# Differential attention with a gated FFN: exponentials kept in SBUF, maxima around the combination, gate product on VectorE, FFN at steps 22 to 25

## What was changed

Five things change. The exponential of the second map and the combined map are written to a buffer in SBUF (`pp`, three parts) and no longer over the scores in PSUM, so the scores of step n + 2 wait for the exponentials of step n and not for the low half. VectorE does the first maxima of step n + 2 before the combination of step n + 1 and the second right behind it (before: the first behind the combination, the second behind the low half); ScalarE's exponentials are split likewise. The FFN products are at steps 22 to 25 (before: 10 to 13), and group 2's v projections at steps 14 and 15 (before: 15 and 16). The FFN bias is added in the PSUM bank, tanh reads it there, and VectorE makes the gate product from PSUM (before: GpSimd, in two operations), after which the bank is free. The v bias is loaded per group into one of two buffers and scaled within the add. Besides, the normalised x halves take the gate's memory, and the next batch's are written at steps 14, 16, 18 and 19 (before: 15, 17, 18, 19).

```diff
-FFN_STEP = 10
+FFN_STEP = 22
...
-        at = (None, PROJ_AT, PROJ_AT[:6] + (7, 8), (0, 1, 1, 2, 3, 3, 4, 5))[g]
+        at = (None, PROJ_AT, PROJ_AT, (0, 1, 1, 2, 3, 3, 4, 5))[g]
...
-X_SPLIT = {15: 0, 17: 1, 18: 2, 19: 3}
+X_SPLIT = {14: 0, 16: 1, 18: 2, 19: 3}
...
-        pp = sb("pp", [P, S], F32)
+        pp = sb("pp", [P, 3, S], F32)
...
-        vbias = sb("vbias", [P, G, E], F32)
+        vbias = sb("vbias", [P, 2, E], F32)
+        vscale = sb("vscale", [P, G], F32)
...
-        xh = [t[:].bitcast(F16).rearrange("p (s h) -> p s h", s=2) for t in (res, xres)]
-        xh += [aq[:, 2 * u:2 * u + 2, :].bitcast(F16) for u in range(2)]
+        xh = [gate[:, k, :].bitcast(F16).rearrange("p (s h) -> p s h", s=2) for k in range(NT)]
...
# SyncE
+                if n and s % STEPS == 0 and n // STEPS + 1 < G * B:
+                    load_v(n // STEPS + 1)
...
# TensorE, scores(n)
-                wait(pe, ph_lo, n - 1)
+                wait(pe, exp_done, 2 * n - 2)
...
# ScalarE
-                    act.wait_ge(fill_free, n + 1)
-                    wait(act, gate_done, f.gate)
-                    wait(act, v_lo, f.v)
-                    run(t2, gate[:, j, :], ACT.Tanh, scale=0.5).then_inc(tanh_done, 1)
+                    act.wait_ge(biased, f.gate + 1)
+                    wait(act, gated, f.gate - NT + 1)
+                    if f.gate // NT + 1 < B:
+                        act.wait_ge(xT_done[j], 16 * (f.gate // NT + 2))
+                    run(gate[:, j, :], bank, ACT.Tanh, scale=0.5).then_inc(tanh_done, 1)
...
+            def exps(n, m):
                 u, w = n % 2, place(n)[3]
...
+                if m:
+                    wait(act, eps_done, n - 5)
+                    wait(act, ph_lo, n - 1)
+                else:
+                    wait(act, comb_done, n)
+                act.wait_ge(max_done, 2 * n + 2 - m)
+                out = pp[:, 1 + u, 0:w] if m else pp[:, 0, 0:w]
+                run(out, sc_ps[u][:, m, 0:w], ACT.Exp, bias=ebias[:, u, m:m + 1], scale=-1.0,
+                    accum_out=psum_l[:, n % 6, m:m + 1]).then_inc(exp_done, 1)
...
+                if n + AHEAD < NSTEPS and not late:
+                    exps(n + AHEAD, 1)
                 if n + AHEAD - 1 < NSTEPS:
                     p_hi(n + AHEAD - 1)
                 if late:
                     square_o(n - 1)
+                    if n + AHEAD < NSTEPS:
+                        exps(n + AHEAD, 1)
                 if n:
                     normalised(n - 1)
                 if n + AHEAD < NSTEPS:
-                    exps(n + AHEAD)
+                    exps(n + AHEAD, 0)
...
# VectorE
-                    tt(v32[:], bank.rearrange("p (a e) -> p a e", a=2),
-                       vbias[:, g, :].unsqueeze(1).broadcast_to([P, 2, E]), ALU.add).then_inc(fill_free, 1)
+                    t = f.v // 2
+                    dve.wait_ge(ld_vb[t % 2], 16 * (t // 2 + 1))
+                    stt(out=v32[:], in0=vbias[:, t % 2, :].unsqueeze(1).broadcast_to([P, 2, E]), scalar=vscale[:, g:g + 1],
+                        in1=bank.rearrange("p (a e) -> p a e", a=2), op0=ALU.mult, op1=ALU.add).then_inc(fill_free, 1)
                 elif kind == "ffn":
                     dve.wait_ge(fill_done, n + 1)
-
-                    wait(dve, gated, f.gate - NT + 1)
-                    tt(gate[:, j, :], bank, fbias[:], ALU.add).then_inc(fill_free, 1)
+                    tt(bank, bank, fbias[:], ALU.add).then_inc(biased, 1)
...
+            def gating(f):
+
+                dve.wait_ge(tanh_done, f.gate + 1)
+                stt(out=gate[:, f.j, :], in0=gate[:, f.j, :], scalar=1.0, in1=fbank[f.bank], op0=ALU.add, op1=ALU.mult)\
+                    .then_inc(fill_free, 1)
...
-                stt(out=sc_ps[u][:, 1, 0:w], in0=sc_ps[u][:, 1, 0:w], scalar=coef[:, u:u + 1], in1=pp[:, 0:w],
+                stt(out=pp[:, 1 + u, 0:w], in0=pp[:, 1 + u, 0:w], scalar=coef[:, u:u + 1], in1=pp[:, 0, 0:w],
                     op0=ALU.mult, op1=ALU.add).then_inc(comb_done, 1)
...
+                if n + AHEAD < NSTEPS and not late:
+                    maxima(n + AHEAD, 1)
                 if n + AHEAD - 1 < NSTEPS:
                     combine(n + AHEAD - 1)
                 if n + AHEAD < NSTEPS and not late:
-                    maxima(n + AHEAD, 1)
+                    maxima(n + AHEAD, 0)
                 if n + AHEAD - 1 < NSTEPS:
                     p_lo(n + AHEAD - 1)
                 for f in late:
                     fill(f)
-                if n + AHEAD < NSTEPS:
-                    if late:
-                        maxima(n + AHEAD, 1)
+                if n + AHEAD < NSTEPS and late:
+                    maxima(n + AHEAD, 1)
                     maxima(n + AHEAD, 0)
+                for f in PLAN[n - 1] if n else ():
+                    if f.kind == "ffn":
+                        gating(f)
```

More of the change, by code:

```diff
@@ L40 @@
 AHEAD = 2
-PH = 4 - AHEAD
+PH = 2
 ROUND = (22 << 23) + (1 << 22)
@@ L80, in schedule @@
             steps[2 * k + 1].append(("out", 0, k))
-        steps[FFN_STEP + k].append(("ffn", 0, k))
     if has_next:
@@ L92, in schedule @@
             steps[LAST_STEP + s].insert(0, ("last", p, k))
+    for k in range(NT):
+        steps[FFN_STEP + k].append(("ffn", 0, k))
     return steps
 PROLOGUE = [(kind, 0, j) for kind, j in PROJ]
-X_SPLIT = {15: 0, 17: 1, 18: 2, 19: 3}
+X_SPLIT = {14: 0, 16: 1, 18: 2, 19: 3}
 X_TURN = {21: (0, 1), 22: (2, 3)}
@@ L207, in build @@
         on = sb("on", [P, 2, 2, 2, P], F16)
-        junk = sb("junk", [P, E], BF16)
         v32 = sb("v32", [P, 2, E], F32)
@@ L211, in build @@
         xres = sb("xres", [P, HID], F32)
-        ident = sb("ident", [P, P], F32)
         mask = sb("mask", [P, S], BF16)
-        vbias = sb("vbias", [P, G, E], F32)
+        vbias = sb("vbias", [P, 2, E], F32)
+        vscale = sb("vscale", [P, G], F32)
         obias = sb("obias", [P, HID], F32)
@@ L218, in build @@
         bnat = v32[0:34, 0, 0:P]
-        lam4, lam2 = pp, v32[:, 1, :]
+        lam4, lam2 = pp[:, 0, :], v32[:, 1, :]
         t2 = v32[:].rearrange("p a e -> p (a e)")
@@ L222, in build @@
                for t in (xres, res) for u in range(2)]
-        xh = [t[:].bitcast(F16).rearrange("p (s h) -> p s h", s=2) for t in (res, xres)]
-        xh += [aq[:, 2 * u:2 * u + 2, :].bitcast(F16) for u in range(2)]
+        xh = [gate[:, k, :].bitcast(F16).rearrange("p (s h) -> p s h", s=2) for k in range(NT)]
         spare = pT[:, 1, :, :].rearrange("p c t -> p (c t)").bitcast(F32)
         bT = spare[:, 0:34]
+        ident = spare[:, 256:384]
         babs, bgrp, bound = [spare[:, 64 + 32 * t:96 + 32 * t].rearrange("p (g c) -> p g c", g=G) for t in range(3)]
@@ L261, in build @@
         o_ps = [ps[:, 6, 0:E], ps[:, 7, 0:E]]
+        junk = [ps[:, 6, E:2 * E], ps[:, 7, E:2 * E]]
         ld_small = sem("ld_small")
@@ L266, in build @@
         ld_bias = sem("ld_bias")
+        ld_vb = [sem(f"ld_vb{u}") for u in range(2)]
         ld_w = [sem(f"ld_w{n}") for n in range(16)]
@@ L310, in build @@
         tanh_done = sem("tanh_done")
-        tanh_one = sem("tanh_one")
-        gate_done = sem("gate_done")
+        biased = sem("biased")
         gated = sem("gated")
@@ L380, in _, with load_v @@
                 load_w(n)
-            sp.dma_start(vbias[:].rearrange("p g e -> p (g e)"),
-                         bqkv_d[VC * P:CH].partition_broadcast(P)).then_inc(ld_bias, 16)
+            def load_v(t):
+                g = t % G
+                if t >= 2:
+                    sp.wait_ge(fill_free, fill_of("v", (t - 2) // G, (t - 2) % G, 1) + 1)
+                sp.dma_start(vbias[:, t % 2, :], bqkv_d[VC * P + g * E:VC * P + (g + 1) * E].partition_broadcast(P))\
+                  .then_inc(ld_vb[t % 2], 16)
+            load_v(0)
+            load_v(1)
             sp.dma_start(obias[:], ob_d.partition_broadcast(P)).then_inc(ld_bias, 16)
@@ L396, in _ @@
                 load_w(n)
+            for k in range(NT):
+                sp.wait_ge(xT_done[k], 16)
             sp.dma_start(gate[:], fw_d.rearrange("(k p) h -> p k h", p=P)).then_inc(ld_fw, 16)
@@ L452, in _ @@
                 if s == 0 and b:
-                    sp.wait_ge(xT_done[1], 16 * (b + 1))
                     residual(b - 1, 0)
@@ L458, in _ @@
                         residual(b - 1, (s - 1) // 2)
-                if b == B - 1 and s == LAST_STEP:
+                if b == B - 1 and s == FFN_STEP + 3:
+                    sp.wait_ge(fill_done, fill_of("ffn", b, 0, 1) + 1)
                     residual(b, 0)
-                for k in {FFN_STEP - 1: (0, 1), FFN_STEP: (2, 3)}.get(s, ()):
+                for k in {10: (0, 1), 11: (2, 3)}.get(s, ()):
                     if k == 0:
@@ L588, in _ @@
                 for c in range(4):
-                    last = tr(setup_bank(m)[:, c * P:(c + 1) * P], slot(kind, n // 2)[:, n % 2, c * P:(c + 1) * P], ident[:])
```

(55 more changed lines are left out.)

## The computation

```python
# x: (8, 512, 512) float32
xn = layernorm(x)
q, k, v = split(xn @ Wqkv.T + Wqkv_b)          # 16 q heads, 8 k heads of 128, 4 v groups of 256
p1 = softmax(causal(q[..., 0] @ k[..., 0].T / sqrt(128)))
p2 = softmax(causal(q[..., 1] @ k[..., 1].T / sqrt(128)))
p = p1 - lam * p2
o = p @ v
o = o * rsqrt(mean(o * o) + eps) * subln_w * (1 - LAMBDA_INIT)
s = o @ out_w.T + out_b
g = silu(mxfp4(xn) @ mxfp4(W_ffn).T + b_ffn)   # mxfp4: blocks of 32, a power-of-two scale
return x + s * g
```

## Baseline

| | before |
|---|---|
| time, median of 3 runs | 1753.76 us (1753.6 to 1755.99) |
| profiled execution | 1754.4 us |
| its span | 1752.6 us |
| PE busy | 1538.7 us (88%) |
| DVE busy | 1196.0 us (68%) |
| ACT busy | 885.8 us (51%) |
| POOL busy | 662.4 us (38%) |
| mean of one 128x512 operation of VectorE with a PSUM operand (L940) | 750 ns |
| `pT<-ph` DMA transposes | 256, median 2.7 us to landing |

### Profiler output for the unedited kernel

How to read it: one execution, slowest core, us unless ns; L and a number is a source line. 1 busy time by engine, 2 the same in 40 slices (tenths; PEclk the granted TensorE clock), 3 DMA queues, 4 the chain that set the end, 5 groups by cost and what they waited for, 6 DMA issues and landing times. The chain is left out here.

```text
span 1752.6 us, 28521 instructions
## 1 busy us (share of the span) xinstructions
PE 1538.7 (88%) x9137; PEld 899.8 (51%) x9153; DVE 1196.0 (68%) x3177; ACT 885.8 (51%) x2542; POOL 662.4 (38%) x1161
## 2 busy tenths in 40 slices
PE   2666588999989988999889988999989989899898
PEld 1343355555555555545555555545555546555554
DVE  4467777776777677776677667775777767675682
ACT  4563356535663456535664356634564356533561
POOL 2103542345324443344424443244424443243433
PEclk7778799999999999999999999999999999999999
DMA  7401334333342334333352334324342333422433
GB/s 250 140 4 27 64 67 82 61 88 70 50 91 55 84 73 82 64 78 72 55 87 57 84 73 79 68 46 100 55 85 54 95 63 65 80 54 67 64 76 73
DMA packets 385353, 130.63 MB, mean 75 GB/s; under 512 B 366354, under 2 KB 366900, under 8 KB 385204
## 3 DMA queue, kind: packets, MB, share of 16 engines
q1 hardware_dynamic: 385204, 128.81, 35.4%
HBM read 31.74 MB, written 8.39 MB: 23 GB/s over the span
## 5 line engine op out<-in xcount | busy, mean ns | idle before, releaser
L690 ACT ACTIVATE ph<-ps,small 128x128 f16<-128x128 f32 (+3 forms) x256 | 134.4, 525 | 395.0 <-DVE ps L981 394.4
L1168 POOL TENSOR_SCALAR norm<-psum_l,small 128x1 f32<-128x1 f32 x256 | 88.4, 345 | 584.9 <-ACT pp L681 584.9
L970 DVE CUSTOM_DVE_ANT_0 ps<-ps,mask,ssc 128x384 f32<-128x384 f32 (+3 forms) x512 | 279.7, 551 | 35.9 <-PE ps L547 35.4
L490 PE MATMUL ps<-xT,wqkv 128*128 128x512 f16 x768 | 297.6, 387 | 6.8 <-DVE qkv L940 6.4
L491 PE MATMUL ps<-xT,wqkv 128*128 128x512 f16 x768 | 296.4, 386 | 0.0
L492 PE MATMUL ps<-xT,wqkv 128*128 128x512 f16 x768 | 295.5, 385 | 0.0
L940 DVE SCALAR_TENSOR_TENSOR qkv<-ps,bsc,qkv 128x512 f16<-128x512 f32 x192 | 143.3, 750 | 187.0 <-ACT qkv L658 187.0
L490 PE MATMUL ps<-qkv,pT 128*128 128x256 f16 x640 | 179.6, 281 | 74.3 <-DMA pT<-ph 73.5
L545 PE MATMUL ps<-qkv 128*128 128x384 f16 (+3 forms) x512 | 155.2, 309 | 56.5 <-DVE ph L987 53.6
L490 PE MATMUL ps<-wout,heads 128*128 128x512 f16 x512 | 194.1, 379 | 0.5 <-DVE small L956 0.5
L491 PE MATMUL ps<-wout,heads 128*128 128x512 f16 x512 | 194.0, 379 | 0.0
(11 more groups left out here) (147 smaller groups left out, 3146.9 us busy)
## 6 DMA issues: line engine op xcount, KB each, us to landing
xin<-in_L_attn_hidden_states SPq DMA_DIRECT2D x8, 1024.0 KB, 5.8
xres<-in_L_attn_hidden_states SPq DMA_DIRECT2D x32, 256.0 KB, 2.8
out_x<-res SPq DMA_DIRECT2D x32, 256.0 KB, 2.4
qkv<-in_L_attn_Wqkv_w SPq DMA_DIRECT2D x8, 512.0 KB, 7.3
heads<-in_L_attn_Wqkv_w SPq DMA_DIRECT2D x8, 512.0 KB, 10.7
pT<-ph SPq DMA_TRANSPOSE x256, 2.7
heads<-on SPq DMA_TRANSPOSE x256, 2.5
qkv<-in_L_attn_out_w SPq DMA_DIRECT2D x4, 512.0 KB, 5.6
```

What stands on the lines that cost most here:

```text
L490: mm(out, ah, bh, start=start and j == 0, stop=False)
L690: run(ph[:, n % PH, 0:w], sc_ps[u][:, 1, 0:w], ACT.Copy, scale=sigma).then_inc(ph_hi, 1)
L970: nc.vector.tensor_tensor_reduce(sc, sc, mask[:, S - w:S], ssc[:, c:c + 1], BIG, ALU.add, ALU.min, ebias[:, u, m:m + 1]).then_inc(max_done, 1)
```

## Timing with the edit

Change in run time: -2.4%.

The kernel after took 1712.49 us (median of 4 runs, 1706.57 to 1714.31) against 1753.68 us for the kernel before on the same chip: a ratio of 0.976, 95% interval 0.9732 to 0.9788, 41 us less. The profiled execution was the quickest of the four, 1706.57 us with a span of 1704.8 us, so the traces lie 48 us apart where the medians lie 41 apart, and a saving read from the two traces stands about a sixth too high beside the medians.

What follows compares the result with a forecast made beforehand. TensorE, busy 88% of the span, was taken to bound the kernel. Per batch 4.1 + 1.8 + 0.6 - 1.5 = 5.0 us, times 8 is 40, gives 1714 from 1753.8; predicted 1716 us, 80% range 1697 to 1746.

Steps and rivals of the forecast that it cites:

- the new order: VectorE's second maxima ahead of the low half: transposes issue later, counted only as a cost within 1.5 us per batch.
- The sum of 40 us: Whole kernel: 4.1 + 1.8 + 0.6 - 1.5 = 5.0 us saved per batch, times 8; start and end left alone.
- the empty step 14: Step 14, without a projection: the v projection saves most of 3.5 us idle plus 0.6 us of clock, 4.1 per batch.
- FFN in steps 22 and 23: Steps 22 and 23: two FFN products, about 0.9 us each, cover 1.8 of 5.3 us idle per batch.
- 1.5 us of new waits: Per batch: VectorE's gate product, FFN bank held longer, later transposes, FFN products waiting at steps 24 and 25; 1.5 us lost.
- the 13.5 us of idle time: TensorE's idle time in a steady 201 us batch, said to sit at step 14 and steps 22 and 23.
- the prediction's strongest rival: Transpose wait of about 0.6 us in each of 24 short-filler steps, 14 us per batch, near 1810 us; slower 0.10.
- The scores' earlier release: TensorE's next scores wait only for the exponentials, not the low half; helps a little, 0.6 us per batch.

## Review

### Why the prediction was right on the time and wrong on the new order

**The time.** Forecast were 1716 us and 1697 to 1746; measured were 1712.49 us and a ratio of 0.976 (0.9732 to 0.9788). Forecast were 5.0 us in each of eight batches. In the profiled run, itself 6 us under the median, the six middle batches gave 6.8 each and the first 8.7, and the last lost 1.8. The sum of 40 us is in part luck: it left out the gain of the new order (about 21 us) and took more for the empty step 14 than the v projection brought as the last piece (33 us for about 23). The forecast then stood at 1716 us where the sum gives 1714, without a reason.

**The main cause** is that the empty step 14 was filled with a v projection, and that the helping engines were arranged so that they could keep pace with it. With v put back to steps 15 and 16 and all else of the change kept the kernel took 1736.54 us, 24 us more than the kernel after, with TensorE idle 3.4 us at steps 14 to 16 again. The kernel before with three things done to it (v at 14 and 15, the new order of maxima and exponentials, and the x halves a step earlier, beside a buffer of its own for tanh) took 1726.93 us, ratio 0.9837: two thirds of the gain, without the FFN's move, the earlier release of the scores, the gate product on VectorE, or the exponentials in SBUF.

**Step 14, near in size.** The prediction took 4.1 us per batch for filling it; steps 14 to 16 went from 18.06 to 13.43 us, 4.6 us. Not all of that is the v projection's: put back alone, it lost 23 to 24 us, about 3 us per batch. What the prediction didn't see is that the filling needs company. Moved alone in the kernel before, the v projections made it 0.6% slower (1767.27 us). VectorE stood 3.08 us in front of the v add, which had to wait for GpSimd's gate product of step 13's FFN in a shared buffer. With the buffer parted it was still 0.2% slower (1757.92 us); its rows have the same gate product and the v low half on GpSimd in front of the norm, and the scores of step 17 waiting 2.7 us a batch for the low half. The new order brought 1741.51 us with that wait still at 2.3 us, and the x halves a step earlier took it away and brought 1726.93 us. For the x halves the prediction had no term, and there they were worth 0.8%.

**FFN in steps 22 and 23, covered as forecast.** The step reads: "two of the four FFN products, about 0.9 us each, move to steps 22 and 23 and cover 1.8 of the 5.3 us". From the kernel before to the kernel after TensorE's idle time there fell only from 5.42 to 4.35 us, but the new order pulls the other way in the same steps. Compared at the same order, the two products fill 1.4 to 1.6 us of idle time and make the steps hardly longer or not at all:

```
steps 22 and 23, us per batch (idle)
             no FFN there                                FFN there
old order    10.25 (5.42)  kernel before                 10.36 (4.00)  after, old order put back
new order    11.18 (5.88)  before, new order alone       10.92 (4.35)  kernel after
             11.28 (5.92)  after, FFN put back
```

The other two products take back what these give. At steps 24 and 25 the time went from 7.77 to 10.97 us with 1.46 us of idle time, 1.06 of it the wait of an FFN product for the gate product of the one before, which the prediction had foreseen, and 0.40 a wait for transposes of x. The four products left 4.1 us at steps 10 to 13 and took 3.9 us at 22 to 25, so on balance the move shows as 0.2 us a batch; against the kernel with the new order alone it is 0.5 us (3.02 left, 2.56 taken). What keeps 4.35 us idle at steps 22 and 23 is in the timeline of the kernel after at step 23: start, duration, engine and line, with SPq the issues of the DMA queue.

```profile
662.63 2.65 SPq L400 DMA_TRANSPOSE xT<-gate  x2
...
664.56 0.77 DVE L1011 SCALAR_TENSOR_TENSOR ph<-pp,small,ph 128x512 f16<-128x512 f32 x1 [0.46 <-ACT ph L704]
...
665.33 1.27 SPq L433 DMA_TRANSPOSE heads<-on  x1
...
666.69 1.26 SPq L422 DMA_TRANSPOSE pT<-ph  x1
...
670.00 0.28 PE L504 MATMUL ps<-qkv,pT 128*128 128x256 f16 x1 [2.71 <-DMA pT<-ph]
```

The low half is complete at 665.33 us (664.56 + 0.77), and its transpose is issued at 666.69, since the queue is busy issuing the transposes of x and of the heads. It takes another 3.3 us until TensorE may start. More matmuls can't shorten that. With the new order alone the two steps took 0.9 us more in the kernel before (11.18 for 10.25 us), which is of the kind that the prediction had named.

In the last batch the same move costs: its three later FFN products wait for the gate product 1.46, 2.45 and 2.60 us, as one of the two banks is held, by the program, for the output projection that is being gathered.

```profile
1635.14 1.02 PE L529 MATMUL ps<-wffn,xres 128*128 128x512 bf16 x4 [1.46 <-DVE gate L985]
...
1641.22 0.81 PE L529 MATMUL ps<-wffn,res 128*128 128x512 bf16 x3 [2.45 <-DVE gate L985]
...
1646.26 1.02 PE L529 MATMUL ps<-wffn,res 128*128 128x512 bf16 x4 [2.60 <-DVE gate L985]
```

Yet once the gate product reads the bank, the FFN can't stay where it was. With the FFN back at steps 10 to 13, and the x halves back at 15 and 17 with it, the changed kernel took 1744.16 us, with waits of 1.2 to 1.7 us in front of the FFN products.

**The new order, wrong in sign.** This is the step that failed. The prediction counted the order only as a cost, within its 1.5 us of new waits ("the second maxima now ahead of the low half"). With the old order put back the changed kernel took 1735.15 us, 21 us more by the ratios and 23 by the medians, so the order gains 2.6 to 2.8 us per batch there. By the new order the maxima of the next step are there while the combination runs, so ScalarE has an exponential to do where it used to wait for the combination: 395.0 us idle in front of the high half before, 203.1 after, 426.0 with the old order put back. That this is the way to TensorE is argued and not shown, since the order alone brought the same fall in the kernel before (to 178.4 us) and only 0.3% of time (1751.19 us). What is shown is where TensorE gains: with the order alone, the scores' waits for the low half at steps 28 to 31 fell from 1.68 us a batch to 0.02, and in the changed kernel steps 28 to 31 took 19.31 us, 21.22 with the old order. There the prediction hadn't looked: it put the 13.5 us of idle time in two places, steps 14 and 22 to 23, and in the trace these hold 9.1 (with steps 15 and 16), while 4.4 us lay at steps 10 to 13 and 28 to 31. The order pays where the steps are full: 0.3% in the kernel before, 0.9% there once step 14 was filled and tanh had its own buffer (1757.92 to 1741.51 us), 1.2% in the changed kernel. The wait for the transpose that the prediction's strongest rival had in each of 24 steps never opened across them: steps 8 and 9, 16, 20 and 26 to 29 show no idle time at all.

**The scores' earlier release, not contradicted.** The prediction took 0.6 us per batch. With only the scores' old wait put back the changed kernel took 1719.37 us, 5 to 7 us more, or 0.6 to 0.9 per batch, at an interval that overlaps that of the changed kernel.

**New waits, right in size partly by luck.** 1.5 us per batch were taken; 1.46 us opened at steps 24 and 25, and about 0.5 us elsewhere. The later transposes at steps 22 and 23 belong to the same term; the FFN products hid what they cost.

What stays open: of the remaining 14 us between 1726.93 and 1712.49, how much belongs to the scores' release (5 to 7 us when undone alone, not clear of noise), to tanh in the bank, to the FFN's place or to GpSimd's relief. These were not parted, nor was the gate product tried on GpSimd with the FFN at steps 22 to 25, nor the new order with the x halves a step earlier and step 14 left empty.

### What to carry to other kernels

An empty step of the bounding engine is the first place to look, but before filling it, list what its work asks of the other engines and which buffers and in-order queues that shares with the neighbouring steps. The same one-line move was worth -11 us alone, or +24 us as the last piece of a set. The parts of such a change don't add up: of four undone singly, three cost 21 to 34 us each, in a change that brings 41 altogether. And when one engine waits for a product of another, ask whether the next step's independent work could be ready for it at that moment; ordering the maxima ahead of the combination halved ScalarE's idle time in front of the high half at no work. But judge it by the bounding engine: that same fall was worth 0.3% in one kernel and 1.2% in the other. And when a change leaves the idle time of a stage nearly as it was, compare at equal order before calling it without effect; here two products had been hidden there and another part of the change had lengthened the stage.

### What the runs showed of the hardware

A VectorE operation with both tensor operands in SBUF can stand for the length of a GpSimd operation. In the kernel after the combination at 128 columns took 0.35 us with GpSimd idle and 1.22 us beside a GpSimd operation that had started 0.09 us before it; it ended 0.15 us behind that one:

```profile
629.27 0.35 DVE L1005 SCALAR_TENSOR_TENSOR pp<-pp,coef 128x128 f32<-128x128 f32 x1
...
632.33 1.16 POOL L1166 TENSOR_TENSOR qkv<-v,qkv 128x512 f16<-128x512 f32 x1 [1.13 <-ACT qkv L677]
...
632.42 1.22 DVE L1005 SCALAR_TENSOR_TENSOR pp<-pp,coef 128x128 f32<-128x128 f32 x1
...
1093.75 1.35 DVE L1005 SCALAR_TENSOR_TENSOR pp<-pp,coef 128x128 f32<-128x128 f32 x1
1093.80 1.16 POOL L1166 TENSOR_TENSOR qkv<-v,qkv 128x512 f16<-128x512 f32 x1 [1.43 <-ACT qkv L677]
```

With one operand in PSUM, in the kernel before, no combination took longer than 0.76 us (358 to 760 ns over 256 of them); in the kernel after the longest took 1.84 us, and their sum is 174.1 us for 143.2. So moving the combined map to SBUF cost VectorE about 31 us of busy time. It is all in 45 of the 256: the others stay within 0.02 us of the time before at the same width. By the Trainium skill, page "SBUF — State Buffer", section "Who interferes with whom", a VectorE instruction with two SBUF inputs contends with a GpSimd instruction that reads SBUF; the rows above agree. By the Trainium skill, page "SBUF — State Buffer", section "Summary: rules for kernel authors", the one that issues second is blocked until the first is done. The combination at 632.42 us agrees, but the one at 1093.75 us is recorded as starting 0.05 us ahead of the GpSimd operation and was held up all the same, and nine of the 45 are of that kind. So by the recorded starts the one slightly ahead can be the one that waits.
